# A Mamba block and an expert layer on one core: V products and fills in the head, low parts on GpSimd, I - VV' on TensorE and ScalarE, another output stage for the last batch

## The chip, the cores and the metric

One core of a Trainium2 chip runs the kernel. Its engines have queues of their own and meet at semaphores: TensorE (PE in the profile, its weight loads PEld), VectorE (DVE), ScalarE (ACT), GpSimd (POOL), and the DMA queues, fed here by SyncE (SP) and ScalarE. The metric is the device time of one execution in microseconds (us), less is better.

## What is computed

Four batches of 512 tokens of width 128 go through a layer norm with modulation, a Mamba block (256 channels, 16 states), a second norm, and a layer of eight experts of which the gate keeps at most two.

```python
xc = _causal_depthwise_conv(x_main)            # 4 taps
x_conv = silu(xc);  ssm = x_conv @ W_x         # delta_raw, B (16), C (16)
delta = softplus(delta_raw * dt_w + dt_b)
h = exp(delta*A) * h + (delta*x_conv) * B      # scan over the 512 tokens, 16 states
y = (sum_n h_n * C_n + D * x_conv) * silu(z);  x = x + ga * (y @ W_out)
# gate: residual of x against the space of each expert's Vg
proj = (x @ Vg_e) @ Vg_e.T;  residuals = norm(x - proj)
rw = softmax(-residuals);  mask = (rw > 1/8) & top2(rw);  w = rw*mask / sum
out = x + gb * (x @ Wp.T + bp + sum_e w_e * (x @ We_e.T + be_e))
```

All of it is in float32. B rows are spread over the partitions by products with exact bfloat16 parts (high, middle, low), from the seventh step on.

## The kernel before

Channels or tokens lie on the 128 partitions; a tile of 512 columns is one batch (four tiles j of 128 tokens where tokens lie on partitions). The kernel is hand-written: `plan()` makes one list `order` of named pieces, and each engine runs the pieces that have code for it, in that order (`piece` in each engine's block). Numbers after a name are the half h, the tile j or the group i; a name with a dot here, as `nsum.62`, has its batch or step behind the dot. The list is `HEAD`, then the 64 steps `("scan", s)` with s = 16 q + n, batch q and state n, between which pieces stand by their times in tables (`SETUP`, `FRONT`, `BACK`, `SUM`, `SPREAD`; a time of 18.2 puts a piece behind scan 18), then `TAIL` for the last batch.

One step s takes on every engine:

- TensorE: `spread_B(s)` (L1269), the state's B row to all partitions, in PSUM tile Bps, of which there is one; `nsum(s)` (L1250), two products with the identity that add the step's terms up in Yps, with the skip term first at a batch's start.
- ScalarE: `exps` (L666), dA for both halves, three steps ahead.
- DVE: two scans `hs` (L980), and for the next step two products `Dps` (L937) that need B.
- GpSimd: `prod = hs * C` (L558). There are four buffers of `hs` and four of `prod`, so scan s waits for multiplication s-4, and multiplication s for `nsum` s-4.
- SyncE: the load of a C row.

Around the steps stand, for the batch that comes (FRONT), norm, convolution (`pe_x`), `pe_ssm`, `act_rows`, the parts of B (`vec_rest`, `act_mid`, `vec_low`), the softplus (`act_soft`, `soft_correct`, `soft_sum`, `soft_add`), `delta_x`, and z; for the batch that is done (BACK) y, `pe_wout`, `vec_x2`, norm 2, the residuals (`pe_ra`, `pe_rb`, `sq_ra`, `sq_rb`), the gate (`vec_ranka` with `lt` and `eq`, `count_ties` on GpSimd, `vec_rankb`, `vec_gate2`, which ends in w), the experts' products (`pe_c..`, two of four experts for each tile j), their weighting by w on ScalarE (`act_c..`, L908), and the sums on GpSimd. The residual needs M = I - VV' of each expert: `pe_V0`, `pe_V1` (L1396) make VV' and `vec_V` (L1088) subtracts it from the identity, in step 1. In the first batch `vec_rest` (L1041) and `vec_low` (L1050) are DVE's; later `vec_low` is GpSimd's and `vec_rest` DVE's still. GpSimd splits the biases b9 in four pieces (`split_b0` to `split_b3`) and makes `Wog`.

Most products go to three shared PSUM banks G in turn (`bank_plan`): a product waits until the content of the bank before it, three products earlier, has been read. For `pe_c` that is the weighting three blocks earlier.

In the last batch (TAIL, L120) TensorE gets fills with zeros (L1289), wout and x2 go in halves, DVE normalizes (`norm2`, L1006), `vec_mix` (L1205) sums tiles 0 and 1 over the experts on DVE, and tiles 2 and 3 go by ScalarE's weighting and products with the identity (`pe_s2`, `pe_s3`, L1469). Two output DMAs follow.

## Time and profile before

| | before |
|---|---|
| median of 3 runs | 323.98 us (322.43 to 325.31) |
| the profiled execution's own time | 325.01 us |
| its span, first to last instruction | 323.0 us |
| mean granted TensorE clock | 0.968 |
| POOL `prod` (L558), 64 | 148.0 us busy, 2325 ns each |
| DVE `hs` (L980), 128 | 148.7 us busy, 1202 ns each |
| PE `Yps` (L1266), 256 passes | 120.9 us busy |
| ACT `dA` (L675), 128 | 83.5 us busy |
| DVE `Dps` (L937), 128 | 81.3 us busy |

An fp32 product is two passes of a matmul in the profile, so "x4" there can be two matmuls. A row of the timeline is a start, a length, the engine, the line, what is written and read, how many in a row, and in brackets how long the engine had nothing to do before it and what ended that.

### The profile page before, as it was taken

The numbers are of one execution on the slowest core, as the hardware profiler recorded it, in microseconds if no ns is written. First come the engines' busy times: TensorE is split into PE (matmuls) and PEld (weight loads), VectorE is DVE, ScalarE is ACT, GpSimd is POOL, SyncE is SP. The second block draws the span as 40 slices with busy tenths as digits, with TensorE's granted clock in tenths as the row PEclk, the third lists the DMA queues.
The fourth block names the chain that finished last, engine by engine and source line by source line (L and its number), as shares of the span: only waits on it lengthen the run. The fifth ranks groups of instructions, "written<-read, shape, count | busy, mean of one in ns | idle before, by whom it ended". The sixth has DMA issues, their size and how long they took to land.

```text
span 323.0 us, 4130 instructions
## 1 busy us (share of the span) xinstructions
PE 293.1 (91%) x851; PEld 137.5 (43%) x852; DVE 288.9 (89%) x456; ACT 237.8 (74%) x616; POOL 246.5 (76%) x176
## 2 busy tenths in 40 slices
...
DMA packets 15000, 21.18 MB, mean 66 GB/s; under 512 B 1655, under 2 KB 6267, under 8 KB 14974
## 3 DMA queue, kind: packets, MB, share of 16 engines
...
q8 instruction: 8, 0.13, 0.2%
q14 instruction: 18, 0.15, 0.2%
q10 hardware_dynamic: 296, 0.13, 0.2%
...
## 4 chain that ended last, share of the span: by engine, by line
issue 37%; PE 23%; DVE 20%; POOL 16%; ACT 1%; DMA 1%; DVEq 0%; POOLq 0%; ACTq 0%
POOL prod L558 9%; DVE hs L980 7%; DVE Dps L937 5%; PE G L1356 4%; PE G L1432 2%; PE Bps L1276 2%; PE Yps L1266 2%; POOL ew L618 2%; PE G L1342 1%; PE G L1476 1%; PE Yps L1264 1%; PE G L1401 1%; PE G L1467 1%; DMA taps<-in_taps 1%; DVE xn L1013 1%
## 5 line engine op out<-in xcount | busy, mean ns | idle before, releaser
L558 POOL TENSOR_TENSOR prod<-hs,C_sb 128x1024 f32<-128x1024 f32 (+1 forms) x64 | 148.0, 2325 | 21.9 <-DVE hs L980 21.7
L980 DVE TENSOR_TENSOR_SCAN hs<-dA,Dps 128x512 f32<-128x512 f32 x128 | 148.7, 1202 | 0.2
L1266 PE MATMUL Yps<-prod,ident 128*128 128x512 f32 x256 | 120.9, 601 | 2.8 <-POOL prod L558 2.4
L675 ACT ACTIVATE dA<-delta,A 128x511 f32<-128x511 f32 x128 | 83.5, 724 | 3.4 <-DVE delta L1084 2.9
L937 DVE TENSOR_TENSOR Dps<-dx,Bps 128x512 f32<-128x512 f32 x128 | 81.3, 680 | 2.9 <-PE Bps L1276 2.3
L1266 PEld LDWEIGHTS Yps<-prod,ident 128*128 128x128 f32 x256 | 48.2, 193 | 59.1 <-issue 48.3
L908 ACT ACTIVATE ew<-G,w 128x128 f32<-128x128 f32 x104 | 28.3, 431 | 16.4 <-PE G L1467 8.9
L1432 PE MATMUL G<-M,h2T 128*128 128x512 f32 x64 | 31.7, 613 | 0.0
L1356 PE MATMUL G<-hT,Wc 128*128 128x512 f32 (+3 forms) x56 | 27.4, 635 | 0.0
L1467 PE MATMUL G<-W,h2T 128*128 128x512 f32 x52 | 26.6, 591 | 0.0
L1282 PE MATMUL Bps<-bc,selB 96*128 96x512 bf16 x58 | 22.2, 383 | 4.3 <-DVE Dps L937 4.3
L492 POOL TENSOR_TENSOR dlog<-dlog,dw 128x512 f32<-128x512 f32 x7 | 9.3, 1326 | 19.3 <-DVE dlog L492 19.3
L1432 PEld LDWEIGHTS G<-M,h2T 128*128 128x128 f32 x64 | 12.6, 199 | 12.9 <-issue 11.5
L1356 PEld LDWEIGHTS G<-hT,Wc 128*128 128x128 f32 x56 | 11.3, 205 | 14.7 <-issue 14.5
L1282 PEld LDWEIGHTS Bps<-bc,selB 96*128 96x128 bf16 x58 | 5.6, 97 | 27.2 <-DVE Dps L937 19.7
L862 ACT ACTIVATE G<-G 128x128 f32<-128x128 f32 x48 | 12.5, 260 | 6.4 <-PE G L1432 6.4
L618 POOL TENSOR_TENSOR ew<-ew 128x512 f32<-128x512 f32 x12 | 15.7, 1311 | 0.0
L1276 PE MATMUL Bps<-rows,ident 16*128 16x512 f32 x12 | 8.6, 805 | 7.0 <-DVE Dps L937 5.5
L871 ACT ACTIVATE G<-G 128x128 f32<-128x128 f32 x48 | 12.5, 260 | 2.6 <-PE G L1432 2.6
L683 ACT ACTIVATE xn<-x_sb,shift,rstd 128x128 f32<-128x128 f32 x24 | 9.8, 480 | 3.4 <-POOL shift L590 3.4
L1467 PEld LDWEIGHTS G<-W,h2T 128*128 128x128 f32 x52 | 9.9, 191 | 5.5 <-issue 4.3
L922 ACT ACT_TABLE_LOAD x9 | 11.5, 1283 | 0.2
...
## 6 DMA issues: line engine op xcount, KB each, us to landing
...
```

Of the source, the lines that this page charges most:

```text
L558: pool.tensor_tensor(prod[:, s % NPB, 0:halves], hs[:, s % NHB, 0:halves], C_sb[:, s % NC].unsqueeze(1).to_broadcast([P, halves, T]), ALU. ...
L618: pool.tensor_tensor(ew[:, j, 0:4], ew[:, j, 0:4], ew[:, j, 4:8], ALU.add).then_inc(quad_ready, 1)
L675: act.activation(dA[:, s % ND, h, 1:T], delta[:, q % 2, h, 1:T], ACT.Exp, scale=A[:, h, n:n + 1]).then_inc(dA_half if h == 0 else dA_ready, 1)
L908: act.activation(ew[:, j, 4 * i + e], c[:, e * P:(e + 1) * P], ACT.Identity, scale=w[:, j, 4 * i + e:4 * i + e + 1]).then_inc(ew_some if e ...
L937: vec.tensor_tensor(Dps[:, h], dx[:, q % 2, h], Bps[:, s % NBK], ALU.mult).then_inc(dBx_ready, 1)
L980: vec.tensor_tensor_scan(hs[:, s % NHB, h], dA[:, s % ND, h], Dps[:, h], 0.0, ALU.mult, ALU.add).then_inc(scan_done, 1)
L1266: mm = pe.matmul(Yps[:, h], ident[:, :], prod[:, s % NPB, h], start=False, stop=(n == NS - 1))
L1276: pe.matmul(Bps[:, s % NBK], ident[0:NS, n:n + 1].to_broadcast([NS, P]), rows[0:NS, :], start=True, stop=True).then_inc(Bps_done, 1)
L1282: pe.matmul(Bps[:, s % NBK], selB[0:NR, n:n + 1].to_broadcast([NR, P]), bc[:, q % 2], start=True, stop=True).then_inc(Bps_done, 1)
L1356: mm = pe.matmul(g[:, i:], Wc[:, KC - 1 - i, h * P:(h + 1) * P], hT[:, q % 2, 0:T - i], start=(i == 0), stop=(i == KC - 1))
L1432: pe.matmul(g[:, :], h2T[:, q, j * P:(j + 1) * P], M[:, 4 * i:4 * i + 4].rearrange("p e i -> p (e i)"), start=True, stop=True).then_inc(ra ...
L1467: pe.matmul(c, h2T[:, q % NB, j * P:(j + 1) * P], W9[:, i * T:(i + 1) * T], start=False, stop=True).then_inc(c_done, 1)
```

## The change

- `mod_rest` stands earlier in HEAD, and `pe_V0`, `pe_V1` move from step 0 to HEAD, behind `pe_rest`. GpSimd first makes -V (`negV`, one operation), and TensorE adds identity and -VV' in one group; ScalarE copies the sum to M (`act_V0`, `act_V1`). DVE's `vec_V` is gone.
- Between the first and the second B row 12 products with zeros in bfloat16 stand on TensorE (`FILL`).
- `vec_rest` of all batches and `vec_low` of the first are GpSimd's. `vec_rest` now reads `rows` in SBUF, and the bank of `pe_ssm` is free after `act_rows` and the cast of the high part.
- Last batch: wout goes to Bps and Dps and needs no bank; the fills are 9 in one place behind it; DVE and ScalarE normalize two tiles each; `vec_mix` sums tiles 0 to 2, with `pe_c21` in a bank, and only tile 3 goes by ScalarE and `pe_s3`; the output of tile 3 is finished and stored first, then that of tiles 0 to 2 in one DMA.
- All tables FRONT, BACK, SETUP, SUM and SPREAD are new, so pieces stand elsewhere in the loop.

```diff
@@ HEAD, SETUP, TAIL (a line or two of the tables)
+    ("vec_taps0", 0), ("pe_raw", 0), ("pe_ssm", 0), ("pe_rest", 0), ("pe_V0", 0), ("pe_V1", 0), ("vec_pre0", 0), ("vec_pre1", 0), ("act_abs0", 0), ("vec_abs1", 0),
...
+    "pe_z0": 0.11, "act_hi": 0.12, "vec_rest": 0.13, "vec_gcol": 0.28, "act_V0": 0.46, "act_V1": 0.52,
...
-    "vec_y0", "vec_y1", 6, "pe_wout", "vec_x2", "act_rstd2", 6, "norm2", "pe_xT2", "act_h2T",
+    "vec_y0", "vec_y1", "pe_wout", "vec_x2", 9, "act_rstd2", "norm2", "pe_xT2", "act_h2T",
...
+    "pe_c10", "pe_c11", "pe_c20", "pe_c21", "pe_c30", "vec_gate2", "vec_any", "act_c30", "vec_mix",
+    "pe_c31", "act_c31", "pe_any", "pe_s3", "vec_half1", "sp_half1", "vec_half0", "sp_half0", "vec_flag"
@@ banks
-                ("pe_ssm", q): (rest_ready, q + 1), ("pe_raw", q): (softin_ready, 2 * q + 2),
+                ("pe_ssm", q): (hi_ready, q + 1), ("pe_raw", q): (softin_ready, 2 * q + 2),
...
+        shared_banks[("pe_c21", NB - 1)] = (mix_ready, 3 * NE)
@@ gpsimd
+            pool.wait_ge(v_in, 16)
+            pool.tensor_tensor(negV, V, part_of["neg"][0:RV, 0:1].unsqueeze(2).to_broadcast([RV, NE, P]), ALU.mult).then_inc(negV_ready, 1)
...
-                elif name == "vec_low" and q > 0:
+                elif name == "vec_low":
                     low(pool, q)
+                elif name == "vec_rest":
+
+                    pool.wait_ge(hi_ready, q + 1)
+                    pool.wait_ge(rows_ready, q + 1)
...
+                    pool.tensor_tensor(rest[:, :], rows[0:2 * NBC, :], bc[0:2 * NBC, q % 2], ALU.subtract).then_inc(rest_ready, 1)
@@ scalar
+                elif name in ("act_V0", "act_V1"):
+                    i = int(name[-1])
+                    act.wait_ge(V_done, i + 1)
+                    act.copy(M[:, 4 * i:4 * i + 4].rearrange("p e i -> p (e i)"), G[g[0]][:, :]).then_inc(M_ready, 1)
...
                         act.activation(rstd[:, 1, js], lnv[:, 1, js], ACT.Exp, scale=-0.5).then_inc(rstd_ready[1], 1)
+                        j = 2 * i + 1
+                        act.wait_ge(last_shift, i + 1)
...
+                        act.activation(xn[:, 1, j], x_sb[:, q, j], ACT.Identity, scale=rstd[:, 1, j:j + 1],
+                                       bias=shift[:, 1, j:j + 1]).then_inc(xn_ready[1], 1)
@@ vector
-                        for j in range(2):
+                        for j in range(3):
...
-                    js = slice(2 * i, 2 * i + 2)
+                    js, nt = (slice(0, 3), 3) if i == 0 else (slice(3, 4), 1)
@@ tensor
-                    for s in range(B_AHEAD):
-                        spread_B(s)
+                    spread_B(0)
+                    pe.wait_ge(mod_ready, 4)
+                    stay_busy(FILL, Yps[:, 0])
+                    spread_B(1)
...
-                    pe.wait_ge(v_in, 16)
+                    pe.wait_ge(negV_ready, 1)
                     for e in range(4):
-                        mm = pe.matmul(g[:, e * P:(e + 1) * P], V[:, 4 * i + e], V[:, 4 * i + e], start=True, stop=True)
+                        pe.matmul(g[:, e * P:(e + 1) * P], ident[:, :], ident[:, :], start=True, stop=False)
+                        mm = pe.matmul(g[:, e * P:(e + 1) * P], negV[:, 4 * i + e], V[:, 4 * i + e], start=False, stop=True)
...
-                                at = g[:, j * P:(j + 1) * P] if j < 2 else Dps[:, 0, (j - 2) * P:(j - 1) * P]
+                                at = (Bps if j < 2 else Dps)[:, 0, j % 2 * P:(j % 2 + 1) * P]
...
-                    pe.wait_ge(mix_ready, 2 * NE)
+                    pe.wait_ge(mix_ready, 3 * NE - 2)
```

GpSimd's queue in the first steps, before, from the multiplication of step 0 on. `ew<-ew,b9s` and the casts are pieces of the b9 split, `bc<-rest,midt` is `vec_low`.

```order
L558 TENSOR_TENSOR prod<-hs,C_sb 128x1024 [waits C0_in,scan_done]
L586 TENSOR_TENSOR shift<-mv,small 128x4 [waits xn_ready0,stats_ready0]
L590 TENSOR_TENSOR shift<-shift,rstd 128x4 [waits rstd_ready0,mean_negated0]
L595 CAST b9s<-ew 96x1152 [waits b9_in]
L600 TENSOR_TENSOR ew<-ew,b9s 32x1152 [waits prod_ready,b_hi]
L601 TENSOR_TENSOR ew<-ew,b9s 32x1152
L558 TENSOR_TENSOR prod<-hs,C_sb 128x1024 [waits C1_in,scan_done,b_rest]
L558 TENSOR_TENSOR prod<-hs,C_sb 128x1024 [waits C2_in,scan_done]
```

The same place of the changed kernel:

```order
L564 TENSOR_TENSOR prod<-hs,C_sb 128x1024 [waits C0_in,scan_done]
L594 TENSOR_TENSOR rest<-rows,bc 64x512 [waits rows_ready,hi_ready]
L600 TENSOR_TENSOR shift<-mv,small 128x4 [waits xn_ready0,stats_ready0]
L604 TENSOR_TENSOR shift<-shift,rstd 128x4 [waits rstd_ready0,mean_negated0]
L609 CAST b9s<-ew 96x1152 [waits b9_in]
L564 TENSOR_TENSOR prod<-hs,C_sb 128x1024 [waits C1_in,scan_done]
L614 TENSOR_TENSOR ew<-ew,b9s 32x1152 [waits prod_ready,b_hi]
L615 TENSOR_TENSOR ew<-ew,b9s 32x1152
L564 TENSOR_TENSOR prod<-hs,C_sb 128x1024 [waits C2_in,scan_done,b_rest]
```

`rest` has come in, and the two subtractions of the split stand behind the multiplication of step 1 instead of ahead of it. `Wog` and the first batch's `low` follow behind the multiplication of step 3, and `rest` of batch 1 behind that of step 8.

TensorE's queue at the end of the loop, before. L1466 and L1467 are one c block of batch 2, L1266 the last two sums (`prod_rest_ready` is waited for by these alone), L1289 the fills, L1412 wout of the last batch.

```order
L1466 MATMUL G<-b9s,one 128x512 [waits one3_ready,b_ready,h2T_ready,w9_in,ew_ready]
L1467 MATMUL G<-W,h2T 128x512
L1266 MATMUL Yps<-prod,ident 128x512 [waits prod_rest_ready,prod_ready]
L1266 MATMUL Yps<-prod,ident 128x512
L1266 MATMUL Yps<-prod,ident 128x512 [waits prod_rest_ready,prod_ready]
L1266 MATMUL Yps<-prod,ident 128x512
L1466 MATMUL G<-b9s,one 128x512 [waits one3_ready,b_ready,h2T_ready,w9_in,ew_ready]
L1467 MATMUL G<-W,h2T 128x512
L1466 MATMUL G<-b9s,one 128x512 [waits one3_ready,b_ready,h2T_ready,w9_in,ew_ready]
L1467 MATMUL G<-W,h2T 128x512
L1289 MATMUL Bps<-blank 128x512 x6
L1412 MATMUL G<-Wog,y 128x128 [waits scan_done,y_ready,Wog_ready,ew_ready]
```

The same place of the changed kernel. L1481 and L1482 are a c block (the last of eight here), L1459 and L1461 the base, of which the last pair is shown, L1278 the last two sums, L1427 wout, L1301 the fills.

```order
L1481 MATMUL G<-b9s,one 128x512 [waits one3_ready,b_ready,h2T_ready,w9_in,ew_ready]
L1482 MATMUL G<-W,h2T 128x512
L1459 MATMUL G<-b9s,one 128x128 [waits one3_ready,b_ready,h2T_ready,w9_in,ew_ready]
...
L1461 MATMUL G<-W,h2T 128x128
L1278 MATMUL Yps<-prod,ident 128x512 [waits prod_rest_ready,prod_ready]
L1278 MATMUL Yps<-prod,ident 128x512
L1278 MATMUL Yps<-prod,ident 128x512 [waits prod_rest_ready,prod_ready]
L1278 MATMUL Yps<-prod,ident 128x512
L1427 MATMUL Bps<-Wog,y 128x128 [waits y_ready,scan_done,Wog_ready]
...
L1301 MATMUL Dps<-blank 128x512 x9
```

All eight c blocks and the base of batch 2 now stand ahead of the last two sums, where two c blocks and the fills stood between the sums and wout. On DVE the gate of batch 2 moves the other way:

```order
L963 TENSOR_TENSOR Dps<-dx,Bps 128x512 [waits scan_done,dx_ready,Bps_done] x2
L1015 TENSOR_TENSOR prod<-hs,C_sb 128x512 [waits nsum_done,C2_in,scan_done]
L1167 TENSOR_TENSOR lt<-r 128x256 [waits rank_ready,cnt_ready,sqb_done,sqa_done]
L1168 TENSOR_TENSOR eq<-r 128x256
L1149 TENSOR_REDUCE rmin<-res 128x4 [waits ge_ready,res_ready]
L1176 TENSOR_REDUCE rank<-lt 128x32 [waits keep_ready,cnt_ready]
...
L1200 TENSOR_TENSOR w<-fw,rsw 128x32 [waits ew_ready,rsw_ready]
L1006 SCALAR_TENSOR_TENSOR hs<-dA,Dps 128x512 [waits dBx_ready,dA_half,prod_ready]
L1006 SCALAR_TENSOR_TENSOR hs<-dA,Dps 128x512 [waits dBx_ready,dA_ready]
L1015 TENSOR_TENSOR prod<-hs,C_sb 128x512 [waits nsum_done,C3_in,scan_done]
```

This is DVE's queue of the changed kernel from the end of step 62 (L963 makes the last step's inputs) to the last scans (L1006): the whole gate stands between them. Before, `rmin`, `lt` and `eq` stood in step 60 and the rest in step 61.

## Rows read from the trace of the kernel before

**Rows 1.** The page's line of engines: busy us, share of the span, instructions

```profile
PE 293.1 (91%) x851; PEld 137.5 (43%) x852; DVE 288.9 (89%) x456; ACT 237.8 (74%) x616; POOL 246.5 (76%) x176
```

**Rows 2.** DVE's timeline in bare steps and at step 16: start us, us, what

```profile
71.27 2.31 DVE L980 TENSOR_TENSOR_SCAN hs<-dA,Dps 128x512 f32<-128x512 f32 x2
74.68 2.31 DVE L980 TENSOR_TENSOR_SCAN hs<-dA,Dps 128x512 f32<-128x512 f32 x2
...
95.27 0.67 DVE L1048 TENSOR_TENSOR rest<-G,bc 64x512 f32<-64x512 f32 x1
95.87 2.31 DVE L980 TENSOR_TENSOR_SCAN hs<-dA,Dps 128x512 f32<-128x512 f32 x2
```

**Rows 3.** DVE's timeline at the end of the loop

```profile
281.46 2.33 DVE L980 TENSOR_TENSOR_SCAN hs<-dA,Dps 128x512 f32<-128x512 f32 x2
...
286.71 1.28 DVE L1102 TENSOR_TENSOR y<-zz,Yps 128x512 f32<-128x512 f32 x2 [2.14 <-PE Yps L1266]
```

**Rows 4.** DVE's timeline in steps 0 to 2

```profile
28.48 1.22 DVE L980 TENSOR_TENSOR_SCAN hs<-dA,Dps 128x512 f32<-128x512 f32 x1
...
32.45 1.29 DVE L937 TENSOR_TENSOR Dps<-dx,Bps 128x512 f32<-128x512 f32 x2 [0.84 <-PE Bps L1276]
...
35.77 2.31 DVE L980 TENSOR_TENSOR_SCAN hs<-dA,Dps 128x512 f32<-128x512 f32 x2
...
39.36 2.87 DVE L517 TENSOR_TENSOR bc<-rest,midt 32x512 bf16<-32x512 f32 x1
...
43.35 2.31 DVE L980 TENSOR_TENSOR_SCAN hs<-dA,Dps 128x512 f32<-128x512 f32 x2
```

**Rows 5.** DVE's waits from 28 to 284: us, times, longest

```profile
DVE Dps L937 <- PE Bps L1276: 2.3, 3, 0.8
DVE rest L1048 <- ACT bc L811: 0.4, 1, 0.4
```

**Rows 6.** Windows: stretch, PE, PEld, DVE, ACT, POOL busy, then PEclk, DMA, GB/s

```profile
23.20:26.60 3.40, 1.12 (x2) 0.29 (x2) 3.30 (x5) 1.75 (x4) 1.65 (x1) 1.00 0.09 14
26.60:43.70 17.10, 13.35 (x27) 7.00 (x28) 15.91 (x28) 10.71 (x22) 11.80 (x9) 0.50 0.29 93
...
296.30:299.70 3.40, 2.79 (x4) 1.28 (x5) 0.55 (x1) 1.21 (x3) 1.74 (x2) 0.50 0.18 52
```

**Rows 7.** A window, and POOL's timeline from step 12's multiplication on

```profile
41.77:94.45 52.68, 52.23 (x140) 22.76 (x138) 50.75 (x67) 44.47 (x68) 48.11 (x31) 0.98 0.19 56
...
92.13 11.63 POOL L558 TENSOR_TENSOR prod<-hs,C_sb 128x1024 f32<-128x1024 f32 x5
```

**Rows 8.** POOL's groups from 31 to 142: busy us, mean ns | idle before

```profile
L492 POOL TENSOR_TENSOR dlog<-dlog,dw 128x512 f32<-128x512 f32 x4 | 5.0, 1267 | 0.0
...
L610 POOL TENSOR_TENSOR ew<-ew,b9s 32x1152 f32<-32x1152 f32 x1 | 2.4, 2371 | 0.1
...
L517 POOL TENSOR_TENSOR bc<-rest,midt 32x512 bf16<-32x512 f32 x2 | 2.3, 1148 | 0.0
```

**Rows 9.** DVE's timeline in step 48, gate of batch 1

```profile
220.57 2.35 DVE L1156 TENSOR_TENSOR lt<-r 128x256 f32<-128x256 f32 x1
222.84 0.41 DVE L1157 TENSOR_TENSOR eq<-r 128x256 f32<-128x256 f32 x1
```

**Rows 10.** ACT's timeline, weightings of batch 2 (four operations each)

```profile
277.60 6.32 ACT L908 ACTIVATE ew<-G,w 128x128 f32<-128x128 f32 x24 [6.39 <-issue]
```

**Rows 11.** The timeline of the last batch

```profile
291.60 0.42 DVE L1114 TENSOR_TENSOR x_sb<-G,x_sb 128x256 f32<-128x256 f32 x1 [3.60 <-PE G L1412]
...
293.84 3.01 DVE L1013 TENSOR_SCALAR xn<-x_sb,mv,rstd 128x128 f32<-128x128 f32 x4
...
297.17 8.28 PE L1432 MATMUL G<-M,h2T 128*128 128x512 f32 x16
```

**Rows 12.** DVE's timeline of the output stage: the first mix, and the last tiles

```profile
311.00 0.34 DVE L1216 SCALAR_TENSOR_TENSOR acc<-Yps,w,base 128x128 f32<-128x128 f32 x1
...
319.34 0.42 DVE L1230 TENSOR_TENSOR acc<-G,gate 128x256 f32<-128x256 f32 x1 [1.83 <-PE G L1476]
```

More of the change, by code:

```diff
@@ L63 @@
[L63 to L71 removed]
[6 rows of a table removed]
+        "vec_ln1": 0.41, "act_rstd1": 0.78, "vec_shift1": 0.86, "norm1": 0.88, "pe_xT": 2.62, "act_hT": 3.98,
@@ L193 @@
 PLAIN = 6
+FILL = 12
 SHARED_FROM = NB * NS - 2
@@ L468, in piece @@
                     i = int(name[-1])
-                    sp.wait_ge(half_ready, i + 1)
-                    sp.dma_start(out[q].rearrange("(j p) i -> p j i", p=P)[:, 2 * i:2 * i + 2], x_sb[:, q, 2 * i:2 * i + 2]
-                                 ).then_inc(stored, 16)
+                    js = slice(0, 3) if i == 0 else slice(3, 4)
+                    sp.wait_ge((most_ready, half_ready)[i], 1)
+                    sp.dma_start(out[q].rearrange("(j p) i -> p j i", p=P)[:, js], x_sb[:, q, js]).then_inc(stored, 16)
                 elif name == "sp_out":
@@ L1009, in piece @@
                     vec.wait_ge(xT2_done, q)
-                    for j in range(NT):
-                        if j % 2 == 0:
-                            vec.wait_ge(rstd_ready[1], q + j // 2 + 1)
+                    vec.wait_ge(xn_ready[1], NT * q)
+                    for i in range(2):
+                        j = 2 * i
+                        vec.wait_ge(rstd_ready[1], q + i + 1)
+                        vec.scalar_tensor_tensor(shift[:, 1, j + 1:j + 2], mv[:, 1, j + 1:j + 2, 0], -1.0, rstd[:, 1, j + 1:j + 2],
+                                                 ALU.mult, ALU.mult).then_inc(last_shift, 1)
                         vec.tensor_scalar(xn[:, 1, j], x_sb[:, q, j], mv[:, 1, j, 0:1], rstd[:, 1, j:j + 1],
@@ L1040, in piece @@
                     vec.scalar_tensor_tensor(gcol[:, 2], gcol[:, 1], 0.5, gcol[:, 0], ALU.max, ALU.mult).then_inc(gcol_ready, 1)
-                elif name == "vec_rest":
-                    vec.wait_ge(hi_ready, q + 1)
-                    vec.wait_ge(rows_ready, q + 1)
-                    if q > 0:
-                        vec.wait_ge(low_ready, q)
-                        vec.wait_ge(mid_ready, 2 * q)
-                    vec.tensor_tensor(rest[:, :], G[banks[("pe_ssm", q)][0]][0:2 * NBC, :], bc[0:2 * NBC, q % 2], ALU.subtract
-                                      ).then_inc(rest_ready, 1)
-                elif name == "vec_low" and q == 0:
-                    low(vec, q)
                 elif name in ("vec_pre0", "vec_pre1"):
@@ L1087, in piece @@
                     delta_x(vec, q, int(name[-1]))
-                elif name == "vec_V":
-                    for i in range(2):
-                        b = banks[(f"pe_V{i}", 0)][0]
-                        vec.wait_ge(V_done, i + 1)
-                        vec.tensor_tensor(M[:, 4 * i:4 * i + 4], ident[:, :].unsqueeze(1).to_broadcast([P, 4, P]),
-                                          G[b][:, :].rearrange("p (e i) -> p e i", e=4), ALU.subtract
-                                          ).then_inc(M_ready, 1)
                 elif name in ("vec_y0", "vec_y1"):
@@ L1103, in piece @@
                 elif name == "vec_x2":
-                    g = banks[("pe_wout", q)]
                     if q == NB - 1:
@@ L1122, in piece @@
                         return
+                    g = banks[("pe_wout", q)]
                     vec.wait_ge(wout_done, q + 1)
```

117 lines of the change are left out of this document (59 added, 58 removed), and 83 rows, old and new, of tables (BACK, FRONT, HEAD, SETUP).

## The prediction, made before the change was run

> **What bounds the kernel now.** I read the page's engine line first [rows 1]: TensorE is busy for 91% of the span, VectorE (DVE) for 89%, GpSimd (POOL) for 76%. Shares over a span do not say whose work ends the waits, so the second view is DVE's timeline. Once the loop runs, a state of a batch (a "step" below; there are 64, 0 to 63) is two scans and two products, and the next step starts 3.41 us later (71.27 to 74.68) [rows 2]. DVE paces the steps: 64 x 3.42 = 219 us. But the loop runs from 28.48 us [rows 4] to the end of the last scan at 281.46 + 2.33 = 283.8 [rows 3], 255.3 us; the missing 36 are what else stands in DVE's queue. Step 1 shows it [rows 4]: it lasts 7.58 us (35.77 to 43.35), 4.16 more than a bare step, of which a 32x512 subtraction (`low`) took 2.87; the rest is the two subtractions that make M. DVE also waited for TensorE's spread of B three times, 2.3 us in all, and once for ScalarE, 0.4 [rows 5].
>
> TensorE's clock [rows 6]: TensorE worked for 1.12 of the 3.4 us before 26.6 us, then ran at 0.50 (1.2 GHz) for 17 us; for 3.4 us from 296.3 it is at 0.50 again.
>
> POOL is the hidden second bound. From the start of step 1's multiplication (41.77) to the end of step 12's (92.13 and a fifth of 11.63, so 94.45) it worked 48.1 of 52.7 us [rows 7], and a scan may start only when the multiplication four steps before it is done (four buffers `hs`).
>
> **The head, and what DVE gives up.** The V products go into TensorE's idle stretch behind L1305. Each is now an identity and a product: 16 matmuls, 32 fp32 passes of 128 columns. A pass of 512 takes 0.43 at full clock (below), so one of 128 takes 0.11, and all take 3.5 us. The first B row then comes at about 26.9 instead of 24.9, and DVE wants it at 27.7: nothing is lost. Twelve fills of about 0.22, 2.6 us, then keep TensorE at work to about 29.5. A short drop of the clock after 33 is possible, where B rows and one z product stand nearly alone. What goes from DVE: `low` and M of batch 0, 4.1; `rest` four times, 0.67 each with 0.07 of it overlapped [rows 2], 2.4; and 0.4 and 2.3 us of waits [rows 5]. In all 9.2 us, if nothing takes their place.
>
> **What takes their place: POOL.** Scan 1 starts 0.84 (the wait ahead of 32.45) and 0.6 (`rest`) earlier than at 35.77, so at 34.3 [rows 4]; it ends at 36.6 and POOL begins step 1's multiplication at 36.8. From there to the end of step 12's it has the 48.1 us of before; the first part of the b9 split (two subtractions like the one of 2.37, 4.75), which stood ahead of that stretch and is now in it; `low` of batch 0 (1.15); and `rest` of batch 1. POOL's `rest` (64x512) is in no row; it lies between its 32x512 subtraction, 1.15, and its 128x512 ones, 1.27 [rows 8], and I take 1.2. Sum 55.2 us. Step 12's multiplication ends at 92.0, and scan 16, which waits for it, starts there instead of at 95.87 [rows 2]: 3.9 us gained. DVE itself would be there at 88.8: its 60.1 us from 35.77 to 95.87, less 7.2 of the 9.2 that fall there, plus 1.6 for two stalls (`spread.6` waits for `low`, which POOL reaches at 51.5, behind `Wog`; `spread.5` stands behind `nsum.2`), from 34.3. So POOL binds, with 3 us to spare, and a clock drop after 33 us would be hidden.
>
> The Trainium skill's GPSIMD Engine Reference, Engine selection, puts elementwise work on VectorE and gives GpSimd about half its rate for two inputs. The rows agree (0.68 against 1.15 to 1.27); by the page's factor `rest` would take 1.35, 0.15 more on this sum, and the move goes the wrong way where POOL is full.
>
> From step 16 on DVE leads again. Batch 3's `rest` gives 0.6, small waits 0.3. The gates (`lt` to w) then meet a POOL that lags. Batch 1's `lt` took 2.35 us where its twin `eq` took 0.41 [rows 9]: it stood behind a running multiplication. In batch 0 (step 28) POOL will end its multiplication about 1.3 us after `lt` is wanted, and `msk` meets `delta_x1` there (0.7): 2.0 lost. Batch 1 (step 50 instead of 48) gains 0.5: no such collision, but 1.5 us for POOL's tie products lie bare. Batch 2 loses 0.7: its whole gate stands in step 62, and no scan covers the ties. Over the loop: 3.9 + 0.6 + 0.3 - 2.0 + 0.5 - 0.7 = 2.6 us earlier; the last scan ends at 281.2.
>
> **The end of the loop: a new wait.** Before, ScalarE's weightings of batch 2 ran from 277.60, six in 6.32 us, 1.05 each [rows 10], beside steps 62 and 63, and the last two c blocks stood behind the last sum. Now gate 2 ends just before scan 63, and all eight c blocks and the base stand on TensorE's queue ahead of `nsum.62` and `nsum.63`. With three banks each block waits for the weighting three earlier. Call t the start of the weightings: the sixth ends at t + 6.3, the base (1.35) at t + 7.7, the two sums (four passes of 0.43 each, 1.72) at t + 11.2, and y starts at t + 11.3. The last scan starts with the weightings and ends at t + 2.2. So y starts 9.1 us after it; before, 286.71 - 283.79 = 2.9 [rows 3]. Loss: 6.2. Queued behind are wout and the whole last batch.
>
> **The last batch.** y to x2 took 4.89 us (286.71 to 291.60) [rows 3, 11], since two c blocks and six fills stood ahead of wout. Now wout follows y at once; 1.3 for the two y and 1.1 for the narrow matmuls and the semaphore give 2.4. Gain 2.5. From x2 to the first pass of L1432 took 5.57, with a normalization of 3.01 that collided with POOL's sums [rows 11]. Now half of it is on ScalarE, in series with the second half's Ln and Exp, and POOL's sums end at about t + 15.6, just before it begins: 4.7. Gain 0.9. The 16 passes took 8.28, the first ones at clock 0.50 [rows 6, 11]; the other stretches of the loop at full clock have 0.43 a pass, 6.9. Nine fills after wout end 0.7 us before the first transpose, so I expect full clock. Gain 1.4. Output: 24 mix operations instead of 16, and the third block's c comes 0.7 us after the first. At 0.26 each 22 of them end 6.4 us after 311.00, then pe_any and eight matmuls, 2.0: that sum is ready at 319.4, as before (319.34) [rows 12]. Behind it half1 (two operations of about 0.28) and half0 of 384 columns (two of about 0.55) stand instead of two of 0.42: 0.8. The last DMA is half as large again: 0.3. Loss 1.1.
>
> **Sum.** After the last scan 6.2 - 2.5 - 0.9 - 1.4 + 1.1 = +2.5, before it -2.6: -0.1 on the span of 323.0. The profiled execution's own time is 325.01, 1.0 over the median of 323.98; the change is put on the median: **323.9 us**.
>
> **Rivals.**
> 1. *POOL does not bind* (0.15). For it: DVE gives up 9.2 us, and POOL had 4.6 idle in rows 7. It needs shorter POOL work than I count, and gates without collisions. Then the loop ends 7 us earlier: 323.98 + 2.5 - 7 = 319.5.
> 2. *The c blocks do not hold the last sums* (0.10), because gate 2 comes a step earlier or banks free faster. Six weightings in 6.32 us speak against it. Then 6.2 less: 317.7.
> 3. *Slower: DVE and POOL block each other in the gates* (0.22). A gate has six DVE operations that read two SBUF tiles (`lt`, `eq`, `msk`, `keep`, `fw`, w). If POOL is two multiplications behind when a gate starts, another always follows, and each of the six may wait, 1.2 us in the mean, half of 2.35 [rows 9]. Four such waits over the three gates give 4.8 more: 328.7. It decides from three, 3.6 us. Against it: `eq` followed `lt` without a wait [rows 9], and my ledger has POOL almost level at steps 28 and 50. The Trainium skill's SBUF — State Buffer, in "SBUF: two separate sides", calls the shared port pair an exclusive lock for the whole instruction; the 2.35 us agrees.
> 4. *About unchanged*, as worked out above (0.53).
>
> **How the numbers follow.** About 1% (3.2 us) is what a measurement of this kernel can tell from no change. Faster by over 1%: rivals 1 and 2, 0.25. Slower: rival 3, 0.22. The likeliest case has a range of its own, from two collisions more or fewer (2.4) and the clock of the last stage (1.4), of 321 to 326.5. The range takes in most of both sides, and the bounds of `rest` (three times 0.1) are nothing in it: 318.5 to 328.
>
> **What would show it.** Right: scan 16 at 91 to 93 us, with POOL at work without a break from 37 to 92; the last scan ending near 281; some 9 us between it and y, with TensorE's c blocks 1.05 us apart; wout right behind y; the clock at 1.00 from 26.6 to 33 and in the last L1432 stage; half0's DMA last. Wrong: scan 16 before 90, the last scan before 277 or after 284, y less than 5 us after it, or a last normalization that still takes 3 us.

## The result, and the profile after

| | before | changed |
|---|---|---|
| median | 323.21 us (4 runs, 322.41 to 325.31) | 332.90 us (4 runs, 331.15 to 333.96) |
| the profiled execution's own time | 325.01 us | 331.88 us |
| its span | 323.0 us | 330.1 us |
| mean granted TensorE clock | 0.968 | 0.972 |

The ratio of the medians, taken on one chip, is 1.028 (95% interval 1.021 to 1.036): the change makes the kernel about 9 us slower. The predicted time was 323.9 us, its range 318.5 to 328. Executions of one kernel spread by 1 to 2.5%: a ratio of medians here leaves out those over 1.5% above the kernel's fastest, a median in us has them all.

Cut at the places where the prediction cut it, the two profiled spans differ by this much (changed less before; the predicted column is the prediction's own sum):

| stretch | before | changed | predicted | measured |
|---|---|---|---|---|
| start to scan 0 | 28.48 | 30.10 | 0 | +1.6 |
| scan 0 to scan 1 | 7.29 | 8.49 | -1.5 | +1.2 |
| scan 1 to scan 16 | 60.10 | 57.88 | -2.4 | -2.2 |
| scan 16 to the end of the last scan | 187.9 | 187.5 | +1.3 | -0.4 |
| to y | 2.9 | 9.4 | +6.2 | +6.5 |
| y to x2 | 4.89 | 2.54 | -2.5 | -2.3 |
| x2 to the first residual pass | 5.57 | 4.62 | -0.9 | -0.9 |
| from there to the first mix | 13.83 | 14.35 | -1.4 | +0.5 |
| first mix to the end | 12.0 | 15.2 | +1.1 | +3.2 |
| sum | 323.0 | 330.1 | -0.1 | +7.1 |

The table's first stretch has a spread of its own: in only_wout_norm (below), whose code is that of before up to there, scan 0 starts at 26.96 instead of 28.48. So +1.6 there is no measure of a single step; DVE's waits are.

The page's line of engines, beside [rows 1]:

```profile
PE 298.2 (90%) x861; PEld 138.8 (42%) x861; DVE 279.8 (85%) x457; ACT 238.6 (72%) x612; POOL 253.1 (77%) x182
```

DVE is busy for 9.1 us less than before, just what it was said to give up (9.2), and the kernel is slower. DVE's waits from 28 to 284 us, against [rows 5]:

```profile
DVE Dps L963 <- PE Bps L1288: 7.0, 3, 2.6
DVE rank L1176 <- POOL lt L515: 3.6, 3, 1.6
DVE Dps L963 <- PE Bps L1294: 2.1, 2, 1.3
DVE hs L1006 <- POOL prod L564: 0.9, 1, 0.9
```

They come to 13.6 us where there were some 3. The three of `rank` are GpSimd's tie products in the gates. The head, in the timeline of TensorE and DVE, against [rows 4] (the pair of L1415, identity, and L1416, V, stands eight times; L1288 are B rows, L1301 the fills):

```profile
20.99 0.47 PE L1415 MATMUL G<-ident 128*128 128x128 f32 x2
21.39 0.48 PE L1416 MATMUL G<-ew 64*128 64x128 f32 x2
...
27.64 1.63 PE L1288 MATMUL Bps<-rows,ident 16*128 16x512 f32 x2
...
29.20 5.30 PE L1301 MATMUL Yps<-blank 128*128 128x512 bf16 x12
29.30 0.69 DVE L963 TENSOR_TENSOR Dps<-dx,Bps 128x512 f32<-128x512 f32 x1 [2.62 <-PE Bps L1288]
...
34.42 1.36 PE L1288 MATMUL Bps<-rows,ident 16*128 16x512 f32 x2
...
35.82 1.29 DVE L963 TENSOR_TENSOR Dps<-dx,Bps 128x512 f32<-128x512 f32 x2 [2.59 <-PE Bps L1288]
```

The V products last 6.65 us (20.99 to 27.64), 0.21 a pass, and DVE waits 2.6 us for each of the first two B rows: once behind the V products, once behind the fills. The clock, in windows with the columns of [rows 6]:

```profile
24.50:28.10 3.60, 3.60 (x17) 2.46 (x17) 2.18 (x2) 2.11 (x4) 2.29 (x2) 1.00 0.71 225
28.11:34.94 6.83, 6.83 (x15) 2.10 (x14) 3.73 (x4) 4.42 (x8) 1.63 (x1) 0.50 0.24 76
...
297.77:301.18 3.41, 2.14 (x9) 0.95 (x7) 1.23 (x7) 2.36 (x6) 0.49 (x1) 1.00 0.27 77
301.18:304.60 3.42, 3.42 (x6) 1.36 (x5) 0.88 (x2) 1.20 (x2) 0.00 (x0) 0.50 0.00 0
318.25:321.66 3.41, 1.37 (x6) 0.51 (x5) 3.41 (x15) 2.29 (x8) 0.00 (x0) 1.00 0.00 0
321.66:325.07 3.41, 3.41 (x18) 3.40 (x16) 0.26 (x2) 0.00 (x0) 0.00 (x0) 0.50 0.02 5
```

It falls at 28.11, after 3.6 us without a break, V products and the beginning of the first B row, so all the fills run at 0.50 (0.43 each). In the last batch it falls twice, at 301.18, where TensorE had been busy for 2.14 of 3.41 us, and at 321.66, where it had been busy for 1.37 of 3.41.

DVE's timeline at step 16, against [rows 2], and at the end of the loop, against [rows 3, 10, 11], with the 32 weightings of batch 2 on ScalarE (L934), the base and the last sums:

```profile
96.47 2.33 DVE L1006 TENSOR_TENSOR_SCAN hs<-dA,Dps 128x512 f32<-128x512 f32 x2 [0.93 <-POOL prod L564]
```

```profile
281.67 2.33 DVE L1006 TENSOR_TENSOR_SCAN hs<-dA,Dps 128x512 f32<-128x512 f32 x2
...
281.83 8.38 ACT L934 ACTIVATE ew<-G,w 128x128 f32<-128x128 f32 x32 [2.65 <-PE G L1482]
...
289.77 3.60 PE L1278 MATMUL Yps<-prod,ident 128*128 128x512 f32 x8
...
293.41 1.28 DVE L1113 TENSOR_TENSOR y<-zz,Yps 128x512 f32<-128x512 f32 x2 [8.63 <-PE Yps L1278]
...
295.95 0.42 DVE L1124 TENSOR_TENSOR x_sb<-Bps,x_sb 128x256 f32<-128x256 f32 x1 [1.26 <-PE Bps L1427]
...
300.57 8.80 PE L1447 MATMUL G<-M,h2T 128*128 128x512 f32 x16 [0.17 <-issue]
```

And the output stage, against [rows 12]: the first mix, the flag's small product (L1496), the sum of tile 3 (L1491), and the last operation of the output.

```profile
314.92 0.34 DVE L1227 SCALAR_TENSOR_TENSOR acc<-Yps,w,base 128x128 f32<-128x128 f32 x1
...
321.55 0.19 PE L1496 MATMUL Yps<-one,passing 128*1 128x1 f32 x2 [1.94 <-DVE acc L1227]
...
321.67 3.66 PE L1491 MATMUL G<-ew,ident 128*128 128x128 f32 x16
325.37 0.29 DVE L1242 TENSOR_TENSOR acc<-G,gate 128x128 f32<-128x128 f32 x1 [3.45 <-PE G L1491]
...
326.49 0.56 DVE L1245 TENSOR_TENSOR x_sb<-acc,x_sb 128x384 f32<-128x384 f32 x1
```

### The profile page after: what moved, and what is told of

Its sections match the earlier page's. It is cut to its first block, busy times and chain, and to the rows that moved or that the text cites. A ratio compares the mean times of both kernels' runs of the same rounds, so it can differ in the third digit from the quotient of the medians.

```text
span 330.1 us, 4165 instructions
## 1 busy us (share of the span) xinstructions
PE 298.2 (90%) x861; PEld 138.8 (42%) x861; DVE 279.8 (85%) x457; ACT 238.6 (72%) x612; POOL 253.1 (77%) x182
## 4 chain that ended last, share of the span: by engine, by line
issue 39%; PE 27%; DVE 18%; POOL 7%; ACT 6%; DMA 1%; ACTq 0%; DVEq 0%; POOLq 0%
DVE hs L1006 6%; DVE Dps L963 6%; PE Yps L1278 4%; PE G L1370 4%; POOL prod L564 4%; PE G L1447 3%; PE G L1482 2%; ACT dA L690 2%; PE Yps L1301 2%; PE G L1356 1%; PE G L1385 1%; PE G L1491 1%; DVE stats L975 1%; PE G L1416 1%; PE G L1415 1%
## 5 line engine op out<-in xcount | busy, mean ns | idle before, releaser
L1006 DVE TENSOR_TENSOR_SCAN hs<-dA,Dps 128x512 f32<-128x512 f32 x128 | 148.8, 1203 | 1.5 <-POOL prod L564 0.9
L1278 PE MATMUL Yps<-prod,ident 128*128 128x512 f32 x256 | 118.1, 592 | 0.0
L963 DVE TENSOR_TENSOR Dps<-dx,Bps 128x512 f32<-128x512 f32 x128 | 81.4, 681 | 9.0 <-PE Bps L1288 7.0
L1278 PEld LDWEIGHTS Yps<-prod,ident 128*128 128x128 f32 x256 | 48.4, 191 | 48.9 <-issue 47.3
L934 ACT ACTIVATE ew<-G,w 128x128 f32<-128x128 f32 x100 | 27.2, 418 | 13.3 <-PE G L1482 8.8
L1370 PE MATMUL G<-hT,Wc 128*128 128x512 f32 (+3 forms) x56 | 26.6, 620 | 0.9 <-ACT hT L772 0.9
L1482 PE MATMUL G<-W,h2T 128*128 128x512 f32 x52 | 26.6, 591 | 0.0
L1481 PE MATMUL G<-b9s,one 96*128 96x512 bf16 x26 | 9.9, 380 | 2.9 <-ACT ew L934 2.9
L1113 DVE TENSOR_TENSOR y<-zz,Yps 128x512 f32<-128x512 f32 x8 | 5.1, 681 | 8.6 <-PE Yps L1278 8.6
L1482 PEld LDWEIGHTS G<-W,h2T 128*128 128x128 f32 x52 | 9.9, 191 | 5.6 <-issue 4.3
```

Of the source, the lines that this page charges most:

```text
L934: act.activation(ew[:, j, 4 * i + e], c[:, e * P:(e + 1) * P], ACT.Identity, scale=w[:, j, 4 * i + e:4 * i + e + 1]).then_inc(some_done if ...
L963: vec.tensor_tensor(Dps[:, h], dx[:, q % 2, h], Bps[:, s % NBK], ALU.mult).then_inc(dBx_ready, 1)
L1006: vec.tensor_tensor_scan(hs[:, s % NHB, h], dA[:, s % ND, h], Dps[:, h], 0.0, ALU.mult, ALU.add).then_inc(scan_done, 1)
L1278: mm = pe.matmul(Yps[:, h], ident[:, :], prod[:, s % NPB, h], start=False, stop=(n == NS - 1))
L1370: mm = pe.matmul(g[:, i:], Wc[:, KC - 1 - i, h * P:(h + 1) * P], hT[:, q % 2, 0:T - i], start=(i == 0), stop=(i == KC - 1))
L1482: pe.matmul(c, h2T[:, q % NB, j * P:(j + 1) * P], W9[:, i * T:(i + 1) * T], start=False, stop=True).then_inc(c_done, 1)
```

## The experiments

Times are medians, each beside runs of the kernel before on the same chip (medians of 323.2 to 324.8 us); starts, waits and "span" are those of the one profiled execution. The pieces of code are shortened, those of tables in part put in words.

**The head.** First the fills alone:

```diff
-FILL = 12
+FILL = 0
```

> The changed kernel without its twelve fills between the first and the second B row. In the changed kernel they took 5.30 us at clock 0.50, and DVE waited 2.59 us for the second row. Theory A (the fills sit in the path of the B rows): the second row follows the first, that wait goes, scan 1 starts about 2.6 us earlier, and the whole is about 330.3 us, 2.6 less than the 332.9 of the changed kernel. Rival B (GpSimd binds the first sixteen steps whatever DVE gains): scan 16 keeps its start at 96.5 and the time stays at 332.9. Rival C (the fills hold the clock up): without them the clock stays at 0.50 for some 17 us as before, the next B rows are later, and less than 1.5 us is won.

332.3 us (328.5 to 333.8; ratio 1.021, 1.012 to 1.030). The wait for the second row fell from 2.6 to 0.9 us. But the clock then stayed at 0.50 for 20.5 us, DVE waited 3.1 and 2.5 us for B rows in steps 3 and 4, and scan 4 started at 53.23 instead of 49.85. This is what rival C describes: in the trace the fills cost in front and save more behind. The times can't tell it from theory A, as the interval overlaps that of the changed kernel (1.021 to 1.036).

Then the V products back to step 0, without fills:

```diff
-    ... ("pe_rest", 0), ("pe_V0", 0), ("pe_V1", 0), ...
+SETUP: "pe_V0": 0.24, "pe_V1": 0.25, "act_V0": 1.14, "act_V1": 1.16
```

> The changed kernel with its V products back in step 0, behind the second B row, and without the fills; ScalarE still copies M. In the changed kernel the V products took 6.65 us (20.99 to 27.63) and the first B row came behind them: DVE waited 2.62 us for it. Theory A: scan 0 starts about 2.6 us earlier than in head_no_fill and in all 5.2 earlier than in the changed kernel: about 327.7 us. Rival: the same 6.65 us (more at clock 0.50) now stand ahead of the third and fourth B rows, so that 2 us or more come back as waits in steps 1 and 2: about 330.

339.9 us (334.6 to 341.6), 7 more than the changed kernel. Scan 0 did start at 28.53, but at clock 0.50 the 32 passes took 11.4 us ahead of the next B row, and DVE waited for it. Its waits from 28 to 284:

```profile
DVE Dps L963 <- PE Bps L1288: 13.5, 4, 9.3
```

The rival was right, and far too small. Why the V products are so dear: the same without the eight identity products, so that M lacks its identity.

```diff
-    pe.matmul(g[..], ident[:, :], ident[:, :], start=True, stop=False)
-    mm = pe.matmul(g[..], negV[:, 4 * i + e], V[:, 4 * i + e], start=False, stop=True)
+    mm = pe.matmul(g[..], negV[:, 4 * i + e], V[:, 4 * i + e], start=True, stop=True)
```

> The changed kernel without the identity product ahead of each of the eight V products, so that M lacks its identity and the residuals are not the reference's: 16 passes of 128 columns instead of 32. Theory A (a pass costs 0.21 us here whatever its columns, since 32 of them took 6.65): the passes take about 3.3 us, the first B row comes 3.3 us earlier, DVE's wait of 2.62 us for it goes and scan 0 starts near 27.5; the whole 330.3. Rival (the two kinds of product in turn, 128 and 64 rows deep, make it slow): the 16 passes take 1.8 us. On the clock: if it falls near 28 whatever stands there, the fills still run at 0.50 and the second B row waits as before.

328.2 us (ratio 1.013, 1.009 to 1.018). TensorE's timeline:

```profile
20.81 2.05 PE L1415 MATMUL G<-ew 64*128 64x128 f32 x16
22.79 1.12 PE L1288 MATMUL Bps<-rows,ident 16*128 16x512 f32 x2
23.84 4.45 PE L1301 MATMUL Yps<-blank 128*128 128x512 bf16 x12
```

16 passes in 1.98 us, 0.12 each: the rival's number, not theory A's. But the clock fell here too, at 23.9, with TensorE busy for the whole 3.4 us before it (20.40 to 23.80) and no turn between V and identity products; the fills took 4.45 us. So cheaper V products alone don't keep the clock up, and what let it fall there is not shown. An identity product dear by itself is still a rival to the turn. So the products were grouped, with pe_any moved as well (below):

```diff
+    for e in range(4):
+        pe.matmul(g[..], ident[:, :], ident[:, :], start=True, ...)
+    for e in range(4):
+        mm = pe.matmul(g[..], negV[:, 4 * i + e], V[:, 4 * i + e], start=False, ...)
```

> out_any_last with another order of the V products: of each four experts first the four identity products, then the four with V, instead of in turn. In the changed kernel 32 passes in turn took 6.65 us, 0.21 each; without the identity the 16 that were left took 2.05, 0.13 each. Theory A (the turn between products of 128 and of 64 rows is what costs): 32 passes at 0.13 take 4.1 us, the first B row comes 2.5 us earlier and DVE's wait of 2.6 us for it goes; the whole 2 to 2.5 us less than out_any_last's 330.2, 328. Rival (an identity product is dear by itself): the 32 passes still take 6 us or more, and the time stays at 330.

326.6 us (ratio 1.005, 1.000 to 1.010), beside 1.018 of out_any_last, which differs from it in the order of these products alone. Each identity product here sets a start mark, which discards the identity of those before it in the bank, so M lacks part of its identity in this kernel and in hybrid; the work is the same. TensorE's timeline (the next B row follows at 25.96):

```profile
21.63 1.14 PE L1415 MATMUL G<-ident 128*128 128x128 f32 x8
22.70 1.16 PE L1417 MATMUL G<-ew 64*128 64x128 f32 x8
```

All 32 passes take 4.33 us (21.63 to 25.96), 0.135 each, and the fills run at full clock (2.54 us for 11). Scan 1 starts at 34.60 instead of 38.08 in out_any_last. So neither the identity product nor a V product is dear by itself; their turn is. Two other rivals are settled by rows already there. The two products of a turn add to the same columns; so do the eight of pe_s3, whose 8 passes take 1.16 us at full clock in out_any_last (below). And not every change of depth costs: in the base of the changed kernel a pass of 96 rows (bf16) and two of 128 rows (fp32) take turns, three passes of 128 columns in 0.33 us:

```profile
289.10 0.22 PE L1459 MATMUL G<-b9s,one 96*128 96x128 bf16 x1
289.16 0.44 PE L1461 MATMUL G<-W,h2T 128*128 128x128 f32 x2
289.44 0.22 PE L1459 MATMUL G<-b9s,one 96*128 96x128 bf16 x1
```

The Trainium skill's TensorEngine Tiling (Array Packing), Key Properties, says that a change of the tiling mode drains TensorE. No row shows the mode of a product; if 64 rows run in another mode than 128, 0.21 against 0.135 a pass agrees.

**GpSimd's part and the tables.** The old tables under the new code:

```diff
-FRONT, BACK, SETUP, SUM, SPREAD of the changed kernel
+those of before (with "act_V0": 0.46, "act_V1": 0.52)
```

> The changed kernel's code with the tables FRONT, BACK, SETUP, SUM and SPREAD of the kernel before; HEAD, TAIL, the fills and the engines of each piece stay as changed. Theory A: what costs in the loop is the gate and c blocks at its end, and the old tables give 5.3 us back: 327.6 us, with the head's two waits of 2.6 us as they are. Rival (the new tables fit the new engines, the old ones don't): GpSimd's added pieces meet the multiplications at worse places, scan 16 starts after 97, and the time is 330 or more.

336.4 us (ratio 1.041, 1.033 to 1.050). The end of the loop did go as before (y 2.9 us after the last scan), but scan 16 came at 99.1 and scan 48 at 226.1, 7.8 later than in the changed kernel. The rival holds. And the reverse, only GpSimd's part in the kernel before:

```diff
+    elif name == "vec_rest":
...
+        pool.tensor_tensor(rest[:, :], rows[0:2 * NBC, :], bc[0:2 * NBC, q % 2], ALU.subtract)
-    elif name == "vec_low" and q > 0:
+    elif name == "vec_low":
```

> The kernel before with one edit: rest of all batches and low of the first on GpSimd, at the places that the old tables give them. It takes 4.1 us less 1.3 (M stays on DVE) and 2.4 us from DVE, and adds 5.8 us to GpSimd. Theory A (GpSimd binds the first sixteen steps, with 4.6 us of idle time in them): scan 16 starts 1 to 3 us earlier than the 95.87 of before, and the whole is 321 to 323 us. Rival B (rest and low come later on the slower engine, so that the bfloat16 B rows come late, as the waits of 2.1 us for them in the changed kernel): 1 to 3 us are lost, 325 to 327.

337.2 us (ratio 1.036, 1.027 to 1.045), 13 more than before: rival B, with a far larger price. DVE's waits from 26 to 290:

```profile
DVE Dps L946 <- PE Bps L1280: 8.9, 5, 6.4
DVE Dps L946 <- PE Bps L1274: 5.6, 4, 3.5
DVE hs L989 <- ACT dA L683: 4.6, 1, 4.6
```

And ScalarE's, in the same stretch:

```profile
ACT bc L824 <- POOL rest L588: 9.2, 2, 4.6
```

`rest` now stands behind two or three multiplications on GpSimd (in batch 1 behind 7.00 us of them, at 64.54). ScalarE waits 4.6 us for it in each of two batches, and what stands behind that in ScalarE's queue is late: dA (the 4.6 above), and xn, for which TensorE stood idle for 5.8 us ahead of the B row of the longest wait, 6.4. With GpSimd's part on GpSimd the new tables do better than the old ones (332.9 against 336.4 us).

**The end of the loop.** The old places for batch 2's gate and experts:

```diff
-BACK[2]: "vec_ranka": 14.30, ..., "pe_c30": 15.38, "pe_base": 15.60
+BACK[2]: "pe_base": 11.50, "vec_ranka": 12.33, ..., "pe_c30": 16.02
```

> The changed kernel with the pieces of batch 2's residual, gate and experts at the places that the kernel before gives them (its last table of BACK, from the residual products on), so that the gate stands in steps 60 and 61, the base ahead of it and the last two c blocks behind the last sum. Theory A (the c blocks hold the last sums): the time from the last scan's end to y falls from 9.4 us to about 2.9, but two c blocks then stand between the last sum and wout, so wout starts about 5.3 earlier: 327.6 us. Rival (the weightings of the c blocks are what TensorE waits for, wherever they stand): wout starts as late as now, 332.9.

334.1 us (ratio 1.032, 1.025 to 1.038): no gain, and neither the theory nor the rival whole. From the last scan to the first residual pass it took 13.9 us instead of 16.6, but scan 52 to the end of the last scan took 46.8 instead of 44.8 (lt 2.56, two late B rows). Then the blocks alone:

```diff
-BACK[2]: "pe_c11": 14.35, ..., "pe_c31": 15.39, "pe_base": 15.60
+BACK[2]: all from "pe_c11" on at 16.01 and later, behind nsum.63
```

> The changed kernel with five c blocks of batch 2 (from pe_c11 on), its base and what follows from them moved behind the last two sums; the gate stays in step 62. Theory A (the work ahead of wout is what costs, wherever the last sums stand): y starts some 3 us after the last scan instead of 9.4, but wout waits for the same five blocks (1.08 each) and the base (1.35), so x2 comes no earlier than now, 11.9 us after the last scan, and the time stays within 1 us of 332.9. Rival (the wait of y is itself the loss, as the prediction's step has it): wout follows y, x2 comes 5 us or more earlier, 328.

332.9 us (ratio 1.024, 1.015 to 1.033). DVE's timeline (the last scan ends at 286.32):

```profile
289.24 1.28 DVE L1116 TENSOR_TENSOR y<-zz,Yps 128x512 f32<-128x512 f32 x2 [2.14 <-PE Yps L1281]
297.41 0.42 DVE L1127 TENSOR_TENSOR x_sb<-Bps,x_sb 128x256 f32<-128x256 f32 x1 [6.88 <-PE Bps L1430]
```

y waits 2.9 us instead of 9.4, and x2 comes 11.1 after the last scan instead of 11.95. Theory A: the wait only moved behind y. What costs is that five blocks and the base are left to do behind the last scan.

**The output stage.** The flag's product behind the sum of tile 3:

```diff
-    "pe_c31", "act_c31", "pe_any", "pe_s3",
+    "pe_c31", "act_c31", "pe_s3", "pe_any",
```

> The changed kernel with the flag's product (pe_any, which waits for the mix) behind pe_s3 on TensorE instead of ahead of it. In the changed kernel TensorE stood idle for 1.94 us before it (319.61 to 321.55), the clock fell to 0.50 at 321.66, and the 16 passes of pe_s3 took 3.66 us. Theory A (the flag's product holds pe_s3, and the clock falls behind the idle time): pe_s3 runs beside the end of the mix, ends near 322, and the time from the first mix to the end falls from 15.2 us to about 12: 329.6 us instead of 332.9. Rival (the mix and the output operations of DVE set the end): 1 us is won at most, 332.

330.2 us (ratio 1.018, 1.008 to 1.028). The timeline at the end:

```profile
319.65 1.16 PE L1491 MATMUL G<-ew,ident 128*128 128x128 f32 x8
...
321.00 1.16 PE L1491 MATMUL G<-ew,ident 128*128 128x128 f32 x8 [0.19 <-ACT ew L934]
...
322.20 0.29 DVE L1242 TENSOR_TENSOR acc<-G,gate 128x128 f32<-128x128 f32 x1
```

The sum runs beside the mix at full clock. First mix to end is 13.4 us: 1.8 less than changed, 1.4 more than before. That is a good half of theory A's 3.2; the mix and the output operations set the rest.

**What is worth keeping.** From the kernel before, wout and the shared normalization alone:

```diff
-    "vec_y0", "vec_y1", 6, "pe_wout", "vec_x2", "act_rstd2", 6, "norm2", "pe_xT2", "act_h2T",
+    "vec_y0", "vec_y1", "pe_wout", "vec_x2", 9, "act_rstd2", "norm2", "pe_xT2", "act_h2T",
```

> The kernel before with the first part of the change to the last batch alone: wout to Bps and Dps, no fills ahead of it and nine behind x2, and the normalization shared by DVE and ScalarE. The order at the end of the loop and the output stage stay. Theory A (the parts that were gained in the changed kernel add up): y to x2 falls from 4.89 us to about 3.7 (two c blocks stay ahead of wout), x2 to the first residual pass from 5.57 to about 4.6: 2.1 us less, about 322. Rival (the clock falls behind the idle time where the fills were taken away): the residual passes take 8.8 us instead of 8.28 and half of the gain goes, 323.5.

323.1 us (ratio 0.995, 0.991 to 0.999), 0.5% less than before. y to x2 is 3.6 us, as expected. x2 to the first residual pass stayed at 5.6: GpSimd's sums of batch 2 still ran, and an xn that took 0.34 in the changed kernel took

```profile
290.98 1.39 DVE L1022 TENSOR_SCALAR xn<-x_sb,mv,rstd 128x128 f32<-128x128 f32 x1
```

Then the parts joined, the changed loop up to step 48 and before's end:

```diff
 only_wout_norm, with
+HEAD, SETUP, FRONT, BACK[0], BACK[1] and the fills of the changed kernel, V products grouped
+SUM and SPREAD: those of the changed kernel for steps 0 to 47
+vec_rest and vec_low on gpsimd, act_V0 and act_V1 on scalar
```

> What gained in the changed kernel, joined: its head with the grouped V products and the fills, M by ScalarE, rest and low on GpSimd, its tables for the first three quarters of the loop; from step 48 on the sums, B rows, the gate and the experts of batch 2 at the places of the kernel before (the gate in steps 60 and 61, two c blocks behind the last sum); the last batch as in only_wout_norm, with the output stage of before. Theory A (the head and the first sixteen steps gain what the V products and the late second row took): scan 16 near 93 us, the loop's end 1 to 2 us earlier than the 283.8 of before, the tail 37.9 us as in only_wout_norm: 320 to 322. Rival (the tables of two kernels don't fit at the seam, as in end_gate_early, where lt waited 2.6 us and the B rows came late in steps 57 and 59): 324 or more.

326.8 us (321.4 to 329.0). In the profiled execution (326.7) scan 16 came at 92.5, but at the seam DVE waited 4.5 us for one B row (step 53): the rival. The execution of 321.4 us, with a mean granted clock of 1.00, lies where theory A has it, so the wait is no full account of the median. The old loop was kept whole from here on. First with the fills (in HEAD mod_rest moves ahead of soft_sum0):

```diff
-    for s in range(B_AHEAD):
-        spread_B(s)
+    spread_B(0)
+    pe.wait_ge(mod_ready, 4)
+    stay_busy(FILL, Yps[:, 0])
+    spread_B(1)
```

> only_wout_norm (323.1 us) with the twelve fills between the first and the second B row, and mod_rest earlier in HEAD so that their bank is free; the V products stay in step 0. In head_no_fill TensorE ran at clock 0.50 for 20.5 us of the head and scan 4 started 3.4 us later than in the changed kernel. Theory A (the fills keep the clock up where TensorE is idle for 5.5 us): B rows at full clock, DVE's waits for them in steps 0 to 3 (2.3 us) mostly go, 321.5. Rival (fills run at 0.50 and delay the second row, as in the changed kernel): 2 us or more are lost, 325.

319.8 us (ratio 0.989, 0.983 to 0.995); and with the grouped V products:

```diff
+    ... ("pe_rest", 0), ("pe_V0", 0), ("pe_V1", 0), ...
+    for e in range(4):
+        pe.matmul(g[..], ident[:, :], ident[:, :], start=(e == 0), ...)
```

> wout_norm_fill with the V products in the head as well, grouped (the four identity products of a bank, then the four with V, the bank's start mark set only by the first), and M copied by ScalarE. rest, low and all tables of the loop stay as in the kernel before. Theory A (what gained in the changed kernel's head, without GpSimd's part): DVE loses M's 1.3 us, the first B row comes at 27 and costs nothing, the clock stays at 1.00 to 32: 1.5 to 3 us less than only_wout_norm, 320.1 to 321.6. Rival (GpSimd binds the first sixteen steps as soon as DVE is 2 us faster): scan 16 is as late after scan 1 as before (60.1 us), and only the 0.7 us ahead of scan 1 are won, 322.4.

**318.1 us** (317.1 to 319.3; ratio 0.981, 0.976 to 0.987), the lowest here: 1.9% faster than before (its interval overlaps that of wout_norm_fill). Its windows in the head and DVE's `low` in step 1:

```profile
28.30:31.70 3.40, 2.95 (x11) 0.92 (x9) 3.22 (x4) 3.40 (x7) 0.84 (x2) 1.00 0.77 261
31.70:33.40 1.70, 0.65 (x2) 0.29 (x2) 1.70 (x7) 0.86 (x2) 1.70 (x1) 0.99 0.02 5
33.40:40.20 6.80, 6.80 (x9) 2.52 (x8) 6.73 (x16) 6.33 (x14) 6.29 (x6) 0.50 0.12 40
```

```profile
38.14 0.67 DVE L519 TENSOR_TENSOR bc<-rest,midt 32x512 bf16<-32x512 f32 x1
```

The clock is low for 6.8 us instead of 17. Scan 1 to scan 16 takes 57.4 us, as little as in the changed kernel, with `rest` and `low` still on DVE. And the `low` of 2.87 us [rows 4] takes 0.67 here: it began just before the end of GpSimd's first subtraction (35.82, 2.37 long), where before it began at 39.36 with the second (39.31, 2.38 long) and ended behind it.

## Why the prediction was wrong

The verdict, about unchanged, missed: the kernel is slower, and by none of the named rivals. Rival 3 wanted collisions in the gates; there are two (lt 1.63 and msk 1.15 in step 28), and they were in the sum. The loss is the sum of steps that were mis-sized.

- **V products (failed).** "A pass of 512 takes 0.43 at full clock (below), so one of 128 takes 0.11, and all take 3.5 us ... nothing is lost." They took 6.65, the B row came at 29.27, DVE waited 2.6. The size holds for passes of one kind (0.12 in v_no_identity), not for two kinds in turn (0.21).
- **Fills (failed).** "Twelve fills of about 0.22, 2.6 us": 5.3 at clock 0.50, and the wait ahead of 32.45 that was to go became 2.6. With grouped V products the forecast comes true: 0.23 a fill, and the clock falls only at 32.7. With V products of one kind alone (v_no_identity) it doesn't. Scan 1 came at 38.59, not 34.3: 4.3 of the 7.2 us between the predicted span and the measured one. The two waits of 2.6 that these steps left are 5.2; DVE reached the first 1 us earlier than before, so 4.2 of the 4.3 are theirs.
- **GpSimd's ledger (right).** "Sum 55.2 us": from 40.97, the start of step 1's multiplication, to scan 16 at 96.47 are 55.5, and scan 16 waited for it. The stalls in steps 4, 5 and 9 were 1.8, 1.3 and 0.8, not 1.6 in all, but lay under it: DVE still waited 0.9 for GpSimd, where "3 us to spare" were counted. So 57.9 from scan 1 to scan 16, as forecast (57.7); only the start was late.
- **Gates (right, one term off).** Batch 0, scan 28 to 30: 11.37 became 13.32, +1.95 (2.0). Batch 1, scan 48 to 52: -0.7 (-0.5). Batch 2, scan 60 to the last scan's end: -0.1 (+0.7).
- **The wait of y (right in size, read too narrowly).** 9.4 us against 9.1. c_behind_sums shows that undoing it brings 0.9 at x2: the loss and the next line's gain are one matter, the work that a gate in step 62 leaves behind the last scan.
- **y to x2, x2 to the residuals (right).** 2.5 for 2.4, 4.6 for 4.7.
- **Clock of the residual passes (failed).** "I expect full clock ... Gain 1.4": 8.8 us at first 0.50, nine fills or not. Of the twelve other profiled kernels with these nine fills ten took 7.0 to 7.1 us, c_behind_sums and only_wout_norm 8.7 and 8.2; the two without them took 8.3 (before) and 8.7. The fills make full clock likely; they don't ensure it. 1.9 us.
- **Output (failed).** "then pe_any and eight matmuls, 2.0": the matmuls took 3.66 at clock 0.50, behind 1.94 idle. The 22 mix operations took 6.5 (6.4). In out_any_last the stage costs 1.4 more than before, near the 1.1 of the forecast. 2.1 us.

To the end of the last scan the forecast was 2.8 us too early (4.3 at scan 1, less 1.5 that later steps gave back), in the tail 4.4: 7.2 together. The medians lie further apart (9.7) than the profiled executions (6.9). In v_grouped_any_last a part of that kind can be seen, in the gate of batch 0 which it shares with the changed kernel:

```profile
145.20:148.62 3.42, 1.29 (x5) 0.40 (x3) 3.18 (x9) 2.04 (x9) 0.00 (x0) 1.00 0.00 0
148.62:152.03 3.41, 2.64 (x5) 1.02 (x5) 3.41 (x5) 2.20 (x9) 3.22 (x2) 0.51 0.00 0
...
157.66 1.29 DVE L963 TENSOR_TENSOR Dps<-dx,Bps 128x512 f32<-128x512 f32 x2 [2.10 <-PE Bps L1294]
```

TensorE idles for 2.1 us for want of weightings, the clock falls, and scan 30 to 32 takes 9.05 us instead of 6.83. The profiled execution of the changed kernel has the idle time and not the fall. Whether its executions of 334 us have both is not shown; their mean clock, 0.969, is also that of the one of 331.15.

The Trainium skill's GPSIMD Engine Reference, Engine selection, spoke against moving elementwise work to GpSimd, and was weighed as 0.15 us. The runs agree with it by more: only_low_to_pool lost 13 us, and the fastest kernel leaves both operations on DVE. What costs is less the rate (`rest` took 1.15) than the queue ahead of it, for which ScalarE waited twice 4.6.
